# Key chunks marked ahead, edge rows loaded two steps ahead, and tables and edge values built in a later stage: a graph network on one core

## The chip, the core and the metric

The kernel runs on one core of a Trainium2 chip. TensorE multiplies matrices, VectorE and ScalarE work on element-wise operations, GpSimd (Pool) does some of these and issues indirect DMAs, SyncE (SP) issues the other DMAs. Each engine runs its own list of instructions in order and waits on semaphores for the others. The metric is the device time of one execution in microseconds; lower is better.

## What is computed

A graph of 6250 nodes with 64 features and 200000 edges, sorted by their target, goes through four layers; behind each stands a layer norm of the sum of input and output.

```python
# h: nodes x 64; _segment_sum adds the rows of all edges of one target
x = _layernorm(x + _L0_gnn_ref(x, src, dst, L0_gnn_W, L0_gnn_b))       # mean of h[src], [h, mean] @ W.T + b
x = _layernorm(x + _L1_gnn_ref(x, edge_weight, src, dst))              # two weighted, normalised propagations, mean of three
x = _layernorm(x + _L2_gnn_ref(x, edge_weight1, src, dst, ...))        # per edge: relu([h[src], h[dst], e] @ W1 + b1) @ W2 + b2, summed
x = _layernorm(x + _L3_gnn_ref(x, edge_index, ...))                    # two SAGE convolutions, 64 -> 128 -> 64
```

## The kernel before

The nodes are 50 blocks of 125. The kernel runs six passes (L0, L1A, L1B, L2, L3A, L3B) behind a setup; what matters here are these stages.

- **Keys** (from 223 us). The edges of a target node stand in up to 64 slots of node_rows, five blocks to a chunk, ten chunks. VectorE's `keys()` marks the slots of a chunk that no edge fills (L1887 and L1890) and raises far_rdy; TensorE turns the chunk by 60 small matmuls into PSUM (L1298, two sets of banks) and raises keys_ps; VectorE splits the turned weights into three bf16 pieces (L1898 to L1906) and raises keys_dve, and ScalarE takes the other turned values (keys_act). TensorE may turn chunk c once keys_act and keys_dve have reached c - 1. At the same time Pool splits x into bf16 pieces, ten times five blocks (L570 to L578, parts_rdy), and then issues 50 indirect gathers of wend (L916) and builds some tables (L949 to L954).
- **Build** (304 to 1203 us). For each of the 50 blocks VectorE makes one-hot operands (L1928, L1931, L1935), TensorE multiplies them (`build_block`, L1333) into one block of a dense matrix of edge counts and one of edge weights, ScalarE moves these out of PSUM, and SP stores them to a_counts and a_weights. From block 1 on TensorE also multiplies the block of counts built just before with the pieces of x (`low_dense`, L1306); ahead of block 1 it therefore waits for all ten counts of parts_rdy.
- **Tables and e, then L0** (1203 to 1304 us). SP loads the 200000 values e (`load_e`) when the build's last product is done. VectorE's `sort_tables()` waits for them, splits them in three bf16 pieces (L570 to L578 on 128 x 1564 elements) and fills constant tables for the sort (L2156 to L2168). Then L0's node steps run, five blocks a group. SP stores the pieces (`store_e`) behind the first loads of L1A.
- **L1A and L1B** (1304 to 2205 us). TensorE multiplies the dense weights, which SP loads block by block (`load_a`, L696), with the nodes (L1381). Between these it helps VectorE sort the edges of 30 of the 50 blocks by source (`weights_pass`: sort_runs, sort_ranks, sort_half), and the sorted edges are stored to sorted_edges and sorted_slots.
- **L2** (2205 to 3660 us). 60 chunks, six to a group. Per chunk Pool gathers source rows of the 20 blocks that weren't sorted (L943, eleven indirect DMAs), and TensorE works on a unit of the 30 sorted blocks: SP loads the unit's rows (`load_unit`: keys broadcast into hot_p and hot_q, three copies each, and slot_key per block, two copies), VectorE turns the keys into one-hots (`unit_hots`, L2285), and the slot keys too (`unit_slot_hots`, L2296), TensorE multiplies (L1591, L1594) and collects (L1562). In a step c VectorE does, in this order: hot (L2303, once in three steps), unit_hots(c+1), local_keys (L2310), unit_slot_hots(c), slots_of(c+1) (L2317), arrive(c) (L2324), and once a group the layer norm.

The order on each engine is that of the code as written; there is no scheduler between.

## Time and profile before

| | us |
|---|---|
| three runs, median | 4172.37 |
| lowest and highest of them | 4167.35 and 4187.42 |
| the profiled execution, device time | 4169.51 |
| its span from first to last instruction | 4167.7 |

| engine | busy us | share of the span |
|---|---|---|
| TensorE (PE) | 3327.7 | 80% |
| VectorE (DVE) | 2259.8 | 54% |
| GpSimd (POOL) | 1055.1 | 25% |
| ScalarE (ACT) | 1010.8 | 24% |

The mean granted clock of TensorE was 0.867 of full speed. Busy shares are means over all stages. An operation costs time only where it stands in the chain of work that ends last, so the table says little of a single edit; what an engine waits for in the stage of the edit says more.

### The profile page before, as it was taken

How to read it: one execution, taken by the hardware profiler on the slowest of the kernel's cores; microseconds unless marked ns; L12 is line 12 of the kernel's file. 1: busy time of each engine (PE TensorE's matmuls, PEld its weight loads, DVE VectorE, ACT ScalarE, POOL GpSimd, SP SyncE). 2: the span in 40 equal slices, each digit the busy share in tenths (PEclk: the TensorE clock that was granted, in tenths of full speed). 3: DMA queues.
4: the chain of work that ended last, by engine and by line, in shares of the span. 5: the costliest groups of instructions: out<-in, count | busy, mean ns of one | idle time of the engine just before them, and what ended most of it. 6: DMA issues, size and time to landing. Idle time of an engine off the chain costs nothing.

```text
span 4167.7 us, 127249 instructions
## 1 busy us (share of the span) xinstructions
PE 3327.7 (80%) x56384; PEld 3037.2 (73%) x56384; DVE 2259.8 (54%) x3169; ACT 1010.8 (24%) x2184; POOL 1055.1 (25%) x932
## 2 busy tenths in 40 slices
PE   0849999999966988888883777777667777789899
PEld 0748999999956888888882656556556555688899
DVE  8955777676757777777774334434434343421122
ACT  0016777777740000000000111111111111100000
POOL 5575000000000000000005555455545554401100
PEclk9978999999977999999995777777777777799999
DMA  4316777777773999888872333333333433277797
GB/s 123 94 28 204 280 280 283 264 281 275 280 289 152 396 396 383 354 349 351 363 319 85 110 97 106 94 97 114 100 91 95 119 96 96 82 298 291 266 381 317
DMA packets 285690, 904.35 MB, mean 217 GB/s; under 512 B 97944, under 2 KB 162702, under 8 KB 256850
## 3 DMA queue, kind: packets, MB, share of 16 engines
q1 hardware_dynamic: 235802, 857.37, 53.4%
q0 software_dynamic: 35520, 36.44, 6.1%
q8 instruction: 420, 6.88, 0.7%
q10 hardware_dynamic: 13832, 2.70, 0.3%
q14 instruction: 116, 0.95, 0.1%
HBM read 644.17 MB, written 252.83 MB: 215 GB/s over the span
## 4 chain that ended last, share of the span: by engine, by line
PE 57%; issue 17%; DVE 13%; DMA 6%; DVEq 2%; another core or an unknown queue 2%; ACT 1%; SPq 1%; POOLq 1%; POOL 0%; ACTq 0%
PE ps L1333 13%; PE ps L1562 9%; PE ps L1381 6%; PE ps L1306 5%; PE ps L1376 5%; PE ps L1591 5%; DMA stream<-a_weights 4%; PE ps L1594 4%; PE ps L1557 3%; PE ps L1484 2%; DVE operand_room L2218 2%; DVE operand_room L2235 1%; DMA a_counts<-stream 1%; DVEq L2243 1%
## 5 line engine op out<-in xcount | busy, mean ns | idle before, releaser
L943 POOL DMA_INDIRECT stream<-table,stream x660 | 763.7, 1157 | 2467.6 <-DMA stream<-dst_run 1827.2
L1333 PE MATMUL ps<-operand_room 64*128 64x50 bf16 (+1 forms) x18750 | 640.8, 221 | 28.8 <-issue 16.3
L1333 PEld LDWEIGHTS ps<-operand_room 64*128 64x128 bf16 x18750 | 616.0, 163 | 57.8 <-issue 22.6
L1381 PE MATMUL ps<-stream,node_room 125*64 125x125 f32 x10000 | 573.2, 275 | 51.4 <-DMA stream<-a_weights 44.4
L1381 PEld LDWEIGHTS ps<-stream,node_room 125*64 125x64 f32 x10000 | 551.1, 139 | 61.5 <-DMA stream<-a_weights 49.5
L1054 ACT CAST stream<-ps 128x500 bf16<-128x500 f32 (+2 forms) x700 | 431.2, 633 | 215.1 <-PE ps L1333 168.2
L1054 ACT COPY stream<-ps 128x500 f32<-128x500 f32 (+2 forms) x700 | 422.4, 619 | 0.0
L1181 ACT ACTIVATE node_room<-ps 128x320 f32<-128x320 f32 x300 | 131.5, 438 | 994.0 <-remote 657.1
L1376 PE MATMUL ps<-operand_room,stream 125*125 125x192 bf16 x3750 | 322.8, 248 | 4.4 <-POOLq L579 4.4
L1591 PE MATMUL ps<-operand_room,stream 125*128 125x64 bf16 x3000 | 254.8, 205 | 84.0 <-issue 74.4
L1376 PEld LDWEIGHTS ps<-operand_room,stream 125*125 125x125 bf16 x3750 | 317.8, 138 | 4.6 <-POOLq L579 4.6
L1562 PE MATMUL ps<-node_room 128*64 128x125 f32 x2400 | 269.7, 310 | 64.3 <-issue 42.6
L1594 PE MATMUL ps<-edge_room,stream 128*128 128x64 bf16 x3000 | 251.0, 205 | 74.6 <-issue 73.9
L1935 DVE TENSOR_TENSOR operand_room<-operand_room,node_room 128x2400 bf16<-128x2400 bf16 x200 | 280.3, 1402 | 0.0
L1591 PEld LDWEIGHTS ps<-operand_room,stream 125*128 125x128 bf16 x3000 | 179.4, 105 | 138.2 <-issue 135.5
L1928 DVE TENSOR_TENSOR operand_room<-high_iota,node_room 128x800 bf16<-128x800 bf16 x200 | 115.1, 575 | 279.5 <-PE ps L1333 262.4
L1306 PE MATMUL ps<-edge_room,stream 125*125 125x192 bf16 x2500 | 258.8, 256 | 0.7 <-ACT stream L1054 0.5
L1562 PEld LDWEIGHTS ps<-node_room 128*64 128x64 f32 x2400 | 173.0, 150 | 115.3 <-issue 82.9
L2296 DVE TENSOR_TENSOR node_room<-slot_f,stream 128x625 f32<-128x625 f32 x240 | 182.4, 806 | 124.9 <-remote 82.9
L1594 PEld LDWEIGHTS ps<-edge_room,stream 128*128 128x128 bf16 x3000 | 183.0, 106 | 90.9 <-issue 90.4
L1931 DVE TENSOR_TENSOR operand_room<-low_iota,operand_room 128x2000 bf16<-128x2000 bf16 x200 | 239.0, 1195 | 0.0
L1306 PEld LDWEIGHTS ps<-edge_room,stream 125*125 125x125 bf16 x2500 | 220.4, 141 | 7.9 <-ACT stream L1054 0.7
(292 smaller groups left out, 4211.1 us busy)
## 6 DMA issues: line engine op xcount, KB each, us to landing
stream<-a_weights SPq DMA_DIRECT2D x100, 3125.0 KB, 13.9
a_weights<-stream SPq DMA_DIRECT2D x500, 312.5 KB
stream<-a_counts SPq DMA_DIRECT2D x100, 1562.5 KB, 8.9
a_counts<-stream SPq DMA_DIRECT2D x500, 156.2 KB
stream<-sorted_edges SPq DMA_DIRECT2D x80, 781.2 KB
node_room<-sorted_edges SPq DMA_DIRECT2D x40, 781.2 KB
stream<-dst_run SPq DMA_DIRECT2D x20, 1031.2 KB
stream<-table,stream POOLq DMA_INDIRECT x660
```

The source lines that it names most:

```text
L943: pool.indirect_dma_start(emsg[s][:, t, :], None, tables[L2][:, :], bass.IndirectOffsetOnAxis(src_t[j % 3][:, at:at + 1], 0))\
L1054: ins = act.copy(place, psum)
L1306: ins = pe.matmul(ps_low[jj % 2][0:Q, :], h_of[0:Q, h, :], parts[L0][h // PART][0:Q, h % PART, :], start=h == 0, stop=h == NPP - 1)
L1333: ins = pe.matmul(out if step == 0 else out[:, 1:2], low[s][rows_a, :, t], planes[s][rows_a, t // TI, what, :, t % TI], start=step == 0, s ...
L1376: ins = pe.matmul(ps_sum[SUM_BANK[MATRIX[k]][b]][0:Q, 0:3 * D], a[0:Q, h, :], parts[k][h // PART][0:Q, h % PART, :], start=h == 0, stop=h ...
L1381: ins = pe.matmul(ps_sum[SUM_BANK[MATRIX[k]][b]][half:half + D, 0:Q], tab_in_of(k)[0:Q, h, :], a[0:Q, h, :], start=h < 2, stop=h >= NPP - 2)
L1562: return pe.matmul(sums[half * D:(half + 1) * D, m * Q:(m + 1) * Q], rows_of, hots, start=first, stop=last)
L1591: pe.matmul(ps_unit[w % URING][:, m * D:(m + 1) * D], hot_p[c % HRING][0:Q, some], pparts[0:Q, lo + m, v * D:(v + 1) * D], start=v == 0, s ...
L1594: ins = pe.matmul(ps_unit[w % URING][:, m * D:(m + 1) * D], hot_q[c % HRING][:, some], qparts[:, PE_BLOCKS[b], v * D:(v + 1) * D], start=F ...
L1931: v.tensor_tensor(low[s][:, 0:Q, :], low_iota[:, 0:Q, :], lo_key[:, at].unsqueeze(1).to_broadcast([P, Q, BT]), ALU.is_equal)
L1935: v.tensor_tensor(planes[s][:, :, 1:4], planes[s][:, :, 0:1].to_broadcast(shape), w_key[:, at_w].unsqueeze(3).to_broadcast(shape), ALU.mul ...
L2296: v.tensor_tensor(unit_slot[w % SRING][:, 0:hi - lo, :], slot_f[:, 1:Q + 1].unsqueeze(1).to_broadcast(shape), slot_key[b % 2][:, lo:hi].un ...
```

## The change

It touches three places. TensorE's, ScalarE's and Pool's lists of instructions stay as they are; VectorE's and SP's change.

First, in `keys()` the marking and the split are two functions, and chunk c+1 is marked before chunk c is split. keys_dve is raised by the second operation of the split, the last one that reads PSUM, instead of after all five.

Second, in L2 slot_key has three copies instead of two, and its load raises the same semaphore as the loads of the rows (unit_in, now three instead of two). slot_in is gone, and so are SP's waits on unit_hot and unit_slots; what is left is the wait on unit_ps for the copy that TensorE has read. VectorE's unit_hots(c+1) stands behind arrive(c).

Third, `sort_tables()` runs at the head of L1A instead of ahead of L0, and the split of e is out of it and stands in L1A behind the work of group 1. SP's store_e stands behind the loads of group 3.

```diff
@@ keys
-                for c in range(KCH):
+                def mark_far(c):
                     if c % KG == 0:
                         v.wait_ge(node_in[c // KG], 16 * KG * KC)
...
+                def split_weights(c):
                     v.wait_ge(keys_ps, c + 1)
...
-                    v.tensor_tensor(rest[0], psum, part[0], ALU.subtract)
+                    v.tensor_tensor(rest[0], psum, part[0], ALU.subtract).then_inc(keys_dve, 1)
...
-                    v.sem_inc(keys_dve, 1)
+                for c in range(KCH + 1):
+                    if c < KCH:
+                        mark_far(c)
+                    if c:
+                        split_weights(c - 1)
@@ load_unit (SP)
-                if u >= 2:
-                    sp.wait_ge(unit_hot, u - 1)
                 if u >= HRING:
                     sp.wait_ge(unit_ps, SUB_AT[u - HRING + 1])
...
-                        if b:
-                            sp.wait_ge(unit_slots, LAST_SUB[b - 1] - (NPP // SUB - 1) + 1)
-                        sp.dma_start(slot_key[b % 2], slots_d[b]).then_inc(slot_in, 16)
+                        sp.dma_start(slot_key[b % 3], slots_d[b]).then_inc(unit_in[u % HRING], 16)
@@ unit_hots, unit_slot_hots (VectorE)
-                    v.wait_ge(unit_in[u % 2], 48 * sum(len(PIECES[m]) for m in range(u % 2, u + 1, 2)))
+                    v.wait_ge(unit_in[u % HRING], 16 * sum(LOADS[m] for m in range(u % HRING, u + 1, HRING)))
...
-                        v.wait_ge(slot_in, 16 * (b + 1))
@@ the steps of L2 (VectorE)
-                    if 0 <= c + 1 < NCH:
-                        unit_hots(c + 1)
...
                         arrive(c)
+                    if 0 <= c + 1 < NCH:
+                        unit_hots(c + 1)
@@ sort_tables, weights_pass, run (VectorE)
-                v.wait_ge(e_moved, 16)
-                split(v, [e_pieces[:, i, :] for i in range(3)], e_all[:, :], e_all[:, :], e_split)
                 v.wait_ge(tables_rdy, 4)
...
+                    if k == L1A and g == 1:
+                        v.wait_ge(e_moved, 16)
+                        split(v, [e_pieces[:, i, :] for i in range(3)], e_all[:, :], e_all[:, :], e_split)
...
-                    sort_tables()
...
+                        if k == L1A:
+                            sort_tables()
@@ run (SP)
-                            if k == L1A:
-                                store_e()
                             load_sort(first // 2 * 3 + 2)
                             for g in range(1, GROUPS):
                                 load_a(k, g)
+                                if k == L1A and g == 3:
+                                    store_e()
```

In the keys VectorE's list before is this; the first number of a row is the line, and what stands in brackets is the semaphore it waits on:

```order
L1887 TENSOR_TENSOR stream<-slot_f,deg 125x320 [waits node_in0]
L1890 SCALAR_TENSOR_TENSOR stream<-stream 125x320
L1898 CAST node_room<-ps 128x160x2 [waits keys_ps]
L1900 TENSOR_TENSOR stream<-ps,node_room 128x320
L1902 CAST node_room<-stream 128x160x2
L1904 TENSOR_TENSOR stream<-stream,node_room 128x320
L1906 CAST node_room<-stream 128x160x2
L1887 TENSOR_TENSOR stream<-slot_f,deg 125x320
L1890 SCALAR_TENSOR_TENSOR stream<-stream 125x320
L1898 CAST node_room<-ps 128x160x2 [waits keys_ps]
```

The second pair of marking operations now stands ahead of the first wait on keys_ps (L1878 and L1881 are the old L1887 and L1890, L1891 is the old L1898):

```order
L1878 TENSOR_TENSOR stream<-slot_f,deg 125x320 [waits node_in0]
L1881 SCALAR_TENSOR_TENSOR stream<-stream 125x320
L1878 TENSOR_TENSOR stream<-slot_f,deg 125x320
L1881 SCALAR_TENSOR_TENSOR stream<-stream 125x320
L1891 CAST node_room<-ps 128x160x2 [waits keys_ps]
L1893 TENSOR_TENSOR stream<-ps,node_room 128x320
L1895 CAST node_room<-stream 128x160x2
L1897 TENSOR_TENSOR stream<-stream,node_room 128x320
L1899 CAST node_room<-stream 128x160x2
L1878 TENSOR_TENSOR stream<-slot_f,deg 125x320 [waits node_in1]
```

So each split has the marking of the next chunk ahead of it, and the wait for the next nodes (node_in1) too.

Between the build and L0, VectorE's list before has the split of e and the tables between the last reduction of the build (L1941) and the first addition of L0 (L2353):

```order
L1941 TENSOR_REDUCE node_room<-ps 125x64 [waits dense_done] x2
L570 CAST edge_room<-edge_room 128x1564 [waits e_moved]
L572 TENSOR_TENSOR edge_room<-edge_room 128x1564
L574 CAST edge_room<-edge_room 128x1564
L576 TENSOR_TENSOR edge_room<-edge_room 128x1564
L578 CAST edge_room<-edge_room 128x1564
L2156 CAST junk<-junk 128x128 [waits tables_rdy]
```

Now nothing stands between (L1939 and L2350 are these two lines):

```order
L1939 TENSOR_REDUCE node_room<-ps 125x64 [waits dense_done] x2
L2350 TENSOR_TENSOR node_room<-xcur,rows 125x3200
L2004 TENSOR_TENSOR cat<-node_room,dinv 125x5x64
L2005 COPY cat<-xcur 125x5x64
L2004 TENSOR_TENSOR cat<-node_room,dinv 125x5x64 [waits turned]
```

The wait on e_moved and the five split operations are found further on, in L1A, and the tables just ahead of the first sort.

In the first steps of L2 VectorE's list before has the one-hots of unit 1 (the L2285 that waits on unit_in1) ahead of the slot one-hots of unit 0 (L2296):

```order
L2285 TENSOR_SCALAR stream<-stream,node_f 125x3200 [waits unit_in0]
L2285 TENSOR_SCALAR stream<-stream,next_of 125x3200
L2310 TENSOR_SCALAR stream<-stream 128x33 [waits run_in0]
L2317 TENSOR_TENSOR stream<-slot_f,stream 128x1375
L2285 TENSOR_SCALAR stream<-stream,node_f 125x3200 [waits unit_in1]
L2285 TENSOR_SCALAR stream<-stream,next_of 125x3200
L2296 TENSOR_TENSOR node_room<-slot_f,stream 128x625 [waits slot_in] x4
L2296 TENSOR_TENSOR cat<-slot_f,stream 128x625 [waits slot_in]
L2317 TENSOR_TENSOR stream<-slot_f,stream 128x1375
L2324 TENSOR_TENSOR stream<-stream 128x704 [waits q_used,got0]
```

Now they stand behind the first arrive (L2284, L2294, L2315 and L2322 are the old L2285, L2296, L2317 and L2324):

```order
L2308 TENSOR_SCALAR stream<-stream 128x33 [waits run_in0]
L2315 TENSOR_TENSOR stream<-slot_f,stream 128x1375
L2284 TENSOR_SCALAR stream<-stream,node_f 125x3200 [waits unit_in0]
L2284 TENSOR_SCALAR stream<-stream,next_of 125x3200
L2294 TENSOR_TENSOR node_room<-slot_f,stream 128x625 x4
L2294 TENSOR_TENSOR cat<-slot_f,stream 128x625
L2315 TENSOR_TENSOR stream<-slot_f,stream 128x1375
L2322 TENSOR_TENSOR stream<-stream 128x704 [waits q_used,got0]
L2284 TENSOR_SCALAR stream<-stream,node_f 125x3200 [waits unit_in1]
L2284 TENSOR_SCALAR stream<-stream,next_of 125x3200
```

The slot one-hots and the slots of the next chunk moved ahead of the wait on unit_in1, and arrive too, which waits for Pool's gather (got0).

## Rows read from the trace of the kernel before

**Rows 1.** The page's part 4, the chain that ended last, by engine.

```profile
PE 57%; issue 17%; DVE 13%; DMA 6%; DVEq 2%; another core or an unknown queue 2%; ACT 1%; SPq 1%; POOLq 1%; POOL 0%; ACTq 0%
```

**Rows 2.** Timeline of DVE in the keys: start, duration (us), operation, [idle before <-releaser].

```profile
223.23 0.49 DVE L1887 TENSOR_TENSOR stream<-slot_f,deg 125x320 f32<-125x320 f32 x1 [1.14 <-issue]
...
228.87 0.49 DVE L1898 CAST node_room<-ps 128x320 bf16<-128x320 f32 x1 [4.48 <-PE ps L1298]
...
231.41 0.49 DVE L1887 TENSOR_TENSOR stream<-slot_f,deg 125x320 f32<-125x320 f32 x1
...
303.78 0.33 DVE L1906 CAST node_room<-stream 128x320 bf16<-128x320 f32 x1
```

**Rows 3.** Timeline of PE: first matmuls of blocks 1, 4 and 5 of the build.

```profile
322.33 3.29 PE L1333 MATMUL ps<-operand_room 64*128 64x100 bf16 x96 [0.66 <-DVE operand_room L1935]
...
392.45 3.26 PE L1333 MATMUL ps<-operand_room 64*128 64x100 bf16 x96
...
409.50 3.21 PE L1333 MATMUL ps<-operand_room 64*128 64x100 bf16 x96
```

**Rows 4.** Timeline of POOL: last split operation, first and last of 50 wend gathers.

```profile
292.33 0.45 POOL L578 CAST edge_room<-total 125x320 bf16<-125x320 f32 x1
293.80 1.22 POOL L916 DMA_INDIRECT wend<-running_w,end_i  x1 [1.02 <-issue]
...
387.00 1.21 POOL L916 DMA_INDIRECT wend<-running_w,end_i  x1 [0.30 <-issue]
```

**Rows 5.** Timeline of all engines at 389 us, of which one DVE and one POOL row.

```profile
388.91 1.29 DVE L1931 TENSOR_TENSOR operand_room<-low_iota,operand_room 128x2000 bf16<-128x2000 bf16 x1
...
389.11 1.16 POOL L954 TENSOR_SCALAR_AFFINE_SELECT junk<-junk 128x25 f32<-128x25 f32 x1
```

**Rows 6.** Timeline of DVE from the end of the build to L0.

```profile
1203.06 0.36 DVE L1941 TENSOR_REDUCE node_room<-ps 125x64 f32<-125x192 f32 x1 [4.53 <-PE ps L1306]
1219.39 0.98 DVE L570 CAST edge_room<-edge_room 128x1564 bf16<-128x1564 f32 x1 [15.97 <-DMA edge_room<-e_run]
...
1226.31 0.23 DVE L2156 CAST junk<-junk 128x128 bf16<-128x128 f32 x1
...
1229.30 3.49 DVE L2353 TENSOR_TENSOR node_room<-xcur,rows 125x3200 f32<-125x3200 f32 x1
```

**Rows 7.** Timeline of DVE in L1A (two rows); windows: PE, PEld, DVE, ACT, POOL, PEclk, DMA, GB/s.

```profile
1312.27 0.38 DVE L2215 TENSOR_REDUCE operand_room<-ps 128x50 bf16<-128x100 f32 x1 [4.07 <-PE ps L1474]
...
1385.58 2.37 DVE L2241 TENSOR_TENSOR operand_room<-operand_room 128x4250 bf16<-128x4250 bf16 x1 [2.35 <-PE ps L1484]
...
1250.00:1300.00 50.00, 25.22 (x111) 22.16 (x110) 34.36 (x84) 6.33 (x15) 0.00 (x0) 0.50 0.00 1
```

**Rows 8.** Timelines of DVE and PE at the start of L2, one row each.

```profile
2266.02 1.27 DVE L2285 TENSOR_SCALAR stream<-stream,node_f 125x3200 bf16<-125x3200 bf16 x1 [19.31 <-DMA stream<-sorted_edges]
...
2269.24 1.51 PE L1562 MATMUL ps<-node_room 128*64 128x125 f32 x10 [15.40 <-DVE node_room L2296]
```

**Rows 9.** Waits of DVE, 2240 to 3622 us: us in total, times, longest.

```profile
DVE stream L2285 <- DMA stream<-sorted_edges: 241.1, 34, 19.3
```

**Rows 10.** Pool's gathers of L2: the page's group, the line's durations, timeline rows.

```profile
L943 POOL DMA_INDIRECT stream<-table,stream x660 | 763.7, 1157 | 2467.6 <-DMA stream<-dst_run 1827.2
...
L943 POOL DMA_INDIRECT stream<-table,stream x660: 952/958/5160, 2217.4 to 3620.6; - x165
...
2834.48 1.05 DVE L2285 TENSOR_SCALAR stream<-stream,node_f 125x3200 bf16<-125x3200 bf16 x1 [8.78 <-DMA stream<-sorted_edges]
...
2834.85 1.76 POOL L943 DMA_INDIRECT stream<-table,stream  x1 [0.30 <-issue]
2836.92 1.40 POOL L943 DMA_INDIRECT stream<-table,stream  x1 [0.30 <-issue]
```

**Rows 11.** Timelines of DVE and PE in a tight step, one row each.

```profile
2848.98 0.89 DVE L2324 TENSOR_TENSOR stream<-stream 128x704 f32<-128x704 f32 x1
...
2855.96 0.22 PE L1591 MATMUL ps<-operand_room,stream 125*128 125x64 bf16 x2
```

More of the change, by code:

```diff
@@ L110, in build_program @@
                        for b, lo, hi in spans for h in range(2) if lo < (h + 1) * HALF and hi > h * HALF])
-    PIECE_AT = [sum(len(now) for now in PIECES[:c]) for c in range(NCH + 1)]
+    LOADS = [sum(3 + (h == 0 and lo == 0) for b, h, lo, hi in now) for now in PIECES]
     UNIT = max(sum(hi - lo for b, lo, hi in now) for now in SUBS)
@@ L497, in build_program @@
         slot_kept = sem("slot_kept")
-        slot_in = sem("slot_in")
-        unit_in = [sem(f"unit_in{s}") for s in range(2)]
+        unit_in = [sem(f"unit_in{s}") for s in range(HRING)]
         unit_hot = sem("unit_hot")
@@ L596, in pieces_out @@
             return moves
-        LAST_SUB = [max(SUB_AT[c] + n for c in range(NCH) for n, now in enumerate(SUBS[c]) if now[0] == b)
-                    for b in range(NPE)]
         def turn_of(k, mode):
```

11 lines of the change are left out of this document (5 added, 6 removed).

## The prediction

> **What bounds the kernel now.** I read the chain of waits first, since it says which engine ends last: more than half of it is TensorE, a sixth is issue, and only 13% is VectorE [rows 1]. An edit to VectorE's program is therefore worth something only where TensorE, or a whole stage, stands behind VectorE. So I went to the timelines of the three places that the diff touches, and looked there at what ends the idle time of the engine that is late.
>
> In the **keys** (223 to 304 us) TensorE and VectorE take turns. VectorE marks a chunk and waits 4.48 us until TensorE has turned it, splits the result, and only then marks the next one [rows 2]. Ten chunks take 303.78 + 0.33 - 223.23 = 80.9 us, 8.1 us each, of which 231.41 - 228.87 = 2.54 us is the split. The build follows: its block 1 starts 18.2 us after the last key (322.33 against 304.11) [rows 2, 3].
>
> Between the **build and L0** VectorE has nothing to do but the split of e, which waits 15.97 us for the load of e; after it come the tables, and the first operation of L0 starts at 1229.30, 25.9 us after the last one of the build [rows 6]. L0 itself hangs on VectorE's node steps, so these are microseconds of the span.
>
> In **L2** VectorE waits 241.1 us for rows from sorted_edges in the 1382 us that I looked at [rows 9], which looks like the largest prize. It isn't on the path: in a step of the tightest kind VectorE is through with arrive at 2849.87 and TensorE starts the unit that the next rows feed at 2855.96, 6.1 us later [rows 11]; most other steps leave more. Only at the start of L2 does TensorE stand for it: 15.40 us, while the keys of unit 1 wait 19.31 us for their rows ahead of unit 0's slot one-hots in VectorE's order [rows 8].
>
> **Part A, keys marked a chunk ahead.** Nothing is added: twenty marking operations move forward and one increment moves three operations ahead. With chunk c+1 already marked, TensorE turns it while VectorE splits c. The larger of the two sets the pace: TensorE's 4.48 us, or VectorE's 3.7 us (2.54 for the split, 1.15 for the marking pair, what lies between 223.23 and 228.87 without the wait) [rows 2]. Ten chunks then take 10 x 4.48 + 3.7 = 48.5 us and end at about 272, 32 us sooner; by VectorE's pace alone it would be 264.
>
> That is not the gain, because another wait becomes late. Block 1 of the build needs the pieces of x that Pool splits. Pool ends them at 292.78 and then issues fifty gathers of wend, until 388.21 [rows 4]. Today block 1 starts 29.5 us after those pieces. With keys that end at 272 block 0 would be through at 272 + 18.2 = 290, so block 1 starts with Pool's pieces and no sooner. The gathers behind them also cost: blocks that run beside them take (392.45 - 322.33) / 3 = 23.4 us, a block after them 17.05 us [rows 3]. Today three blocks run beside the gathers; started 29.5 us sooner, four do, since 4 x 23.4 = 93.5 us against 94.4 us of gathers. Block 5 would then start at 292.8 + 93.5 + 0.5 = 386.8 against 409.50: 22.7 us sooner, if Pool's splits are as fast as before.
>
> They won't be quite. Pool's splits, which ran beside a VectorE that mostly waited, now run beside the one-hot operations of block 0. The nearest row is at the end of the gathers: Pool's L954, only 128 x 25 elements, begins at 389.11 while VectorE's L1931 runs, and ends 0.07 us after it, having taken 1.16 us [rows 5]. Bounds: no delay, or every one-hot operation of block 0, about 20 us, added to Pool. Pool has some 20 us of work left at 272 and each takes turns with VectorE, so I take half, 10 us. The gain of part A is 22.7 - 10 = 12.7 us, with 2 and 22.7 as ends.
> The Trainium skill, page "SBUF — State Buffer", section "Who interferes with whom", says that a VectorE instruction with two SBUF inputs contends with a GpSimd instruction that reads SBUF, and that the lock is exclusive for the whole instruction. L954 ending with L1931 agrees with it; by the rule alone the delay would be the 20 us end and the sum 10 us smaller.
>
> **Part B, rows two steps ahead in L2.** The work is the same: 120 one-hot operations, the same loads, one semaphore fewer. The keys of unit c+1 move from the head of the step to behind arrive(c). On SP, row loads lose two waits and keep the one on TensorE's third-last unit, so that loads queued behind them on SP also leave sooner.
> At the start of L2 unit 0's slot one-hots no longer stand behind the rows of unit 1: up to 15.4 us [rows 8]. But Pool has been gathering since 2217.4 [rows 10], and beside gathers TensorE ran at 17.05 / 23.4 = 0.73 of its pace in the build [rows 3], so the work brought forward runs slowly, and the rows of unit 1 land when they did. I take half of the wait, 7 us; ends 5 and 15.4.
> In the other 58 steps I count nothing: what shortens is a wait that stands off the path [rows 9, 11]. The cover has a price if lost: behind arrive the two keys take 2.1 us, and at a group's first step L2303 takes 1.3 us too, together 3.4 of the 6.1 us between 2849.87 and 2855.96 [rows 11].
> What could cost there is Pool. A gather is eleven issues, 660 / 60, with a median of 0.958 us each; the mean is 1.157, so something holds some of them up already. Where VectorE's L2285 ran at 2834.48, the issue beside it took 1.76 us and the next, beside the second of the pair, 1.40 [rows 10]: 0.80 + 0.44 = 1.2 us more per pair. Laying all 60 pairs against all 60 gathers, 49 gathers meet such a pair today; put behind arrive, 57 pairs would fall into a gather. That is 8 to 11 new meetings, 11 x 1.2 = 13 us if all of it lay on the path; I take 0, since what a gather gives is due two chunks later, and keep +13 as an end.
> The same page says in its part on peak rates that a VectorE operation in a two-port mode locks GpSimd out from writing descriptors. The rows agree; the rule by itself would make the sum 13 us smaller.
>
> **Part C, tables and split of e.** L0 starts behind the last operation of the build: 1229.30 - 1203.5 = 25.8 us sooner [rows 6]. The tables, 1229.30 - 1226.31 = 3.0 us, come back at the head of L1A, where VectorE waits 4.07 us for TensorE's first sort [rows 7]: nothing. The split, 1226.31 - 1219.39 = 6.9 us, comes back behind group 1 of L1A. VectorE's idle time about there is 2.35 us, so 6.9 - 2.4 = 4.5 us goes into the chain of sorts that TensorE waits for [rows 7]. Net -21.3 us; ends -25.8 (all hidden) and -15.9 (none of the 9.9 us hidden). SP's store of the e pieces moves behind the fourth group's loads of the same DMA-bound pass: the same bytes, nothing. Would L1A only wait for its matrices? No: from 1250 to 1300 the DMA engines stand still (share 0.00) with its first loads in place [rows 7], so it can start at about 1278.
>
> **The sum.** The profiled execution took 4169.5 us (span 4167.7), 2.9 us under the median. 4169.5 - 12.7 - 7 - 21.3 = 4128.5, so **about 4129 us**.
>
> **Rivals.**
> 1. All three gains come whole: Pool isn't slowed, the split is hidden, L2 starts 15 us sooner: 4169.5 - 22.7 - 15.4 - 25.8 = 4106. For it: Pool's pieces may be done before VectorE's one-hots of block 0 have got far, since only some 20 us of either overlap. Against it: [rows 5].
> 2. Part A does not do what it says in the span: Pool's splits are pushed back by all of block 0's one-hots, or the keys keep their pace because something else than VectorE's marking holds TensorE. Then A gives 2 or nothing and the split and L2's start their small ends: 4169.5 - 2 - 5 - 16 = 4146.
> 3. Slower: the keys behind arrive lengthen every gather. Price: 1.2 us more on each of 58 gathers, on top of what the pairs cost today (a pair may cost more at a gather's head, where arrive and L2317 already hold Pool, than at its tail), with TensorE crawling for as long: 70 us, 4129 + 70 = 4199. It decides from 41 / 58 = 0.7 us per step. For it: 57 of 60 gathers are met at the head. Against it: 49 are met now, and the steps that weren't are the minority.
>
> **Chances.** Forecast (4115 to 4137) 0.5; rival 1 0.15; rival 2 0.2; rival 3 0.05; a part of rival 3's cost or of another in the build, 4152 to 4170, 0.1. Half a per cent, about what a measurement of this kernel can tell from no change, is 21 us: faster means under 4151, slower over 4193. Faster 0.5 + 0.15 + most of rival 2 (0.15) = 0.80, less a little for what I haven't seen: 0.78; same 0.17; slower 0.05. The range takes in the forecast, most of rival 1 and rival 2: 4103 to 4162.
>
> **What would show it.** In the changed profile VectorE's last key operation should end near 272 (264 to 280), Pool's first gather of wend should begin between 294 and 314 and tell its delay, and block 5 of the build should start about 94 us after that. L0's first addition should follow the build's last reduction within 0.2 us, with no 16 us wait for the load of e. In L1A the split should stand between two sorts, with some 4 us more of TensorE's wait there. In L2 TensorE's 15.40 us wait should be gone, VectorE's wait for rows should be near zero, and the steps should take as long as before; if instead the mean of Pool's issues in L2 rises by over 0.06 us (0.7 us over eleven), rival 3 is at work. I'd be wrong above all if the pace of the keys stays at 8 us, or if gathers of wend reach further into the build than four blocks.

## The result, and the profile after

| | before | after |
|---|---|---|
| median of ten runs each, us | 4184.44 | 4058.71 |
| lowest and highest, us | 4167.35 to 4192.28 | 4030.06 to 4077.22 |
| the profiled execution, us | 4169.51 | 4066.33 |
| its span, us | 4167.7 | 4064.6 |
| its mean granted clock | 0.867 | 0.873 |

The ratio is 0.9707, with an interval from 0.9676 to 0.9738: the kernel is 2.9% faster, and the time lies below the predicted range of 4103 to 4162 us. To see where it came from, follow one event after another through the two profiles:

| event | before | after | sooner by |
|---|---|---|---|
| last key operation ends (VectorE) | 304.11 | 270.25 | 33.9 |
| Pool's splits of x end | 292.78 | 304.34 | -11.6 |
| block 1 of the build starts | 322.33 | 304.44 | 17.9 |
| block 5 of the build starts | 409.50 | 407.86 | 1.6 |
| last reduction of the build starts | 1203.06 | 1198.82 | 4.2 |
| first addition of L0 starts | 1229.30 | 1199.10 | 30.2 |
| first gather of L2 is issued | 2217.4 | 2193.7 | 23.7 |
| gather 4 (from 0) is issued | 2300.10 | 2277.54 | 22.6 |
| gather 58 is issued | 3582.57 | 3478.91 | 103.7 |

Up to gather 4 some 23 us are won, and 81 us in the 54 steps of L2 behind it, 23.75 us a step before and 22.25 after. That is the part to which the prediction gave nothing.

**Keys and build.** VectorE's last key operation (answers to [rows 2]):

```profile
269.49 0.76 DVE L1899 CAST node_room<-stream 128x320 bf16<-128x320 f32 x1
```

Pool's last split and its first gather of wend ([rows 4]):

```profile
303.89 0.45 POOL L577 CAST edge_room<-total 125x320 bf16<-125x320 f32 x1
305.35 1.22 POOL L908 DMA_INDIRECT wend<-running_w,end_i  x1 [1.02 <-issue]
```

TensorE in block 1 and from the start of block 4 on ([rows 3]):

```profile
304.44 3.39 PE L1325 MATMUL ps<-operand_room 64*128 64x100 bf16 x86 [13.09 <-POOLq L578]
...
311.35 1.02 PE L1325 MATMUL ps<-operand_room 64*128 64x100 bf16 x19
312.71 0.51 PE L1325 MATMUL ps<-operand_room 64*128 64x100 bf16 x8 [0.34 <-issue]
313.47 0.41 PE L1325 MATMUL ps<-operand_room 64*128 64x50 bf16 x5 [0.26 <-issue]
...
388.50 2.86 PE L1325 MATMUL ps<-operand_room 64*128 64x100 bf16 x77
...
395.13 3.25 PE L1325 MATMUL ps<-operand_room 64*128 64x100 bf16 x96
```

The keys end where they were expected. Block 1 now waits 13.09 us for Pool, and blocks 1 to 3 take (388.50 - 304.44) / 3 = 28.0 us each beside the gathers of wend. A block's matmuls come in groups of up to 96, and a group stands in one row where nothing breaks it, as at 395.13, behind the last gather of wend. Beside the gathers many groups fall into rows of 5 to 30 matmuls with 0.2 to 0.4 us of idle time on "issue" between them (TensorE waits there for nothing that the profile shows). The kernel before has such broken rows beside its gathers too.

**Build to L0, and L1A.** VectorE ([rows 6] and [rows 7]):

```profile
1198.82 0.36 DVE L1939 TENSOR_REDUCE node_room<-ps 125x64 f32<-125x192 f32 x1 [4.50 <-PE ps L1298]
...
1199.10 3.48 DVE L2350 TENSOR_TENSOR node_room<-xcur,rows 125x3200 f32<-125x3200 f32 x1
...
1347.94 2.36 DVE L2237 TENSOR_TENSOR operand_room<-operand_room 128x4250 bf16<-128x4250 bf16 x1
1350.42 0.98 DVE L569 CAST edge_room<-edge_room 128x1564 bf16<-128x1564 f32 x1
...
1357.34 2.37 DVE L2237 TENSOR_TENSOR operand_room<-operand_room 128x4250 bf16<-128x4250 bf16 x1
```

Nothing stands between the build and L0 any more, and the split of e stands between two sorts of L1A.

**L2.** Pool's issue in one step, with columns as in [rows 10], then what TensorE did behind it:

```profile
2829.21 2.18 POOL L935 DMA_INDIRECT stream<-table,stream  x1 [6.37 <-PE ps L1554]
2831.70 1.95 POOL L935 DMA_INDIRECT stream<-table,stream  x1 [0.30 <-issue]
2833.95 1.33 POOL L935 DMA_INDIRECT stream<-table,stream  x1 [0.30 <-issue]
...
2837.03 0.95 POOL L935 DMA_INDIRECT stream<-table,stream  x1 [0.30 <-issue]
...
2844.58 0.95 POOL L935 DMA_INDIRECT stream<-table,stream  x1 [0.30 <-issue]
```

```profile
2838.35 0.19 PE L1586 MATMUL ps<-edge_room,stream 128*128 128x64 bf16 x1 [0.50 <-issue]
...
2841.26 0.47 PE L1549 MATMUL ps<-edge_room,stream 128*128 128x64 bf16 x5 [0.94 <-issue]
...
2847.00 0.77 PE L1549 MATMUL ps<-edge_room,stream 128*128 128x64 bf16 x10 [1.04 <-issue]
```

Pool's first issues are long; VectorE's slots_of, arrive and keys run beside them. The later ones take 0.95 us and start 0.30 us after the one before has ended. Up to about 2838 TensorE works without a break. Then it issues four or five matmuls, stands still for about 1 us with nothing to wait for ("issue"), and so on, until 2847.00, 1.5 us after Pool's last issue is over (2845.53). I call this the crawl below. No load of instructions is on its way then: from 2836 to 2848 us the DMA engines move packets of the program's own DMAs alone. Before, the crawl is the same, only longer: Pool's gather runs from 2823.54 to 2839.59, and TensorE's rows with gaps of 1.08 to 1.13 us stand at 2831.63, 2834.49 and 2837.34.

TensorE's waits over L2, in us in total, times and longest, of before (2294.5 to 3649 us):

```profile
PE ps L1594 <- issue: 133.0, 236, 1.8
PE ps L1591 <- issue: 128.0, 228, 1.8
PE ps L1562 <- issue: 45.3, 127, 1.1
...
PE ps L1557 <- issue: 18.0, 47, 1.0
```

and of after (2271.9 to 3544 us; L1586, L1583, L1554 and L1549 are these lines):

```profile
PE ps L1549 <- issue: 117.3, 209, 1.1
PE ps L1586 <- issue: 62.8, 105, 1.9
PE ps L1583 <- issue: 62.2, 113, 1.2
PE ps L1554 <- issue: 45.9, 111, 1.2
```

The idle time of this kind falls from 324.3 to 288.2 us, which is 36 us of the 82 by which this stretch is shorter; on the units' two lines alone it falls from 261 to 125 us, and most of that returns on L1549 (18.0 to 117.3). TensorE's busy time for the same matmuls falls as well, by 43 us, from 999.1 to 956.3. Yet Pool's issues got longer, as the page's group of Pool's gathers shows (busy us in total, mean ns of one; 1157 before [rows 10]):

```profile
L935 POOL DMA_INDIRECT stream<-table,stream x660 | 799.8, 1212 | 2324.8 <-DMA stream<-dst_run 1800.6
```

So a gather takes longer and the step that holds it is shorter. As the prediction counted, the pair of keys meets 57 gathers in place of 49; it also meets them sooner, in the median 2.3 us behind a gather's first issue in place of 8.2. The experiments go after that.

### The profile page after: what moved, and what is told of

Read it like the earlier page. It is cut to its first block, busy times and chain, and to the rows that moved or that the text cites. A ratio compares the mean times of both kernels' runs of the same rounds, so it can differ in the third digit from the quotient of the medians.

```text
span 4064.6 us, 126925 instructions
## 1 busy us (share of the span) xinstructions
PE 3294.2 (81%) x56384; PEld 3032.6 (75%) x56384; DVE 2265.9 (56%) x3169; ACT 1010.8 (25%) x2184; POOL 1095.3 (27%) x932
## 4 chain that ended last, share of the span: by engine, by line
PE 58%; issue 17%; DVE 11%; DMA 5%; POOL 2%; DVEq 2%; POOLq 2%; another core or an unknown queue 1%; ACT 1%; SPq 1%; ACTq 0%
PE ps L1325 14%; PE ps L1554 10%; PE ps L1373 6%; PE ps L1298 6%; PE ps L1368 5%; PE ps L1583 4%; PE ps L1549 4%; DMA stream<-a_weights 4%; PE ps L1586 4%; PE ps L1476 2%; DVE operand_room L2214 2%; POOL stream L915 2%; DVE operand_room L2231 1%; DVEq L2239 1%
## 5 line engine op out<-in xcount | busy, mean ns | idle before, releaser
L935 POOL DMA_INDIRECT stream<-table,stream x660 | 799.8, 1212 | 2324.8 <-DMA stream<-dst_run 1800.6
L1549 PE MATMUL ps<-edge_room,stream 128*128 128x64 bf16 x1980 | 168.9, 239 | 158.4 <-issue 117.9
L2294 DVE TENSOR_TENSOR node_room<-slot_f,stream 128x625 f32<-128x625 f32 x240 | 183.8, 810 | 181.5 <-remote 157.7
L1549 PEld LDWEIGHTS ps<-edge_room,stream 128*128 128x128 bf16 x1980 | 142.1, 160 | 190.3 <-issue 165.8
L1583 PE MATMUL ps<-operand_room,stream 125*128 125x64 bf16 x3000 | 230.1, 200 | 60.6 <-issue 60.0
L1586 PE MATMUL ps<-edge_room,stream 128*128 128x64 bf16 x3000 | 229.6, 199 | 57.0 <-issue 56.9
L1583 PEld LDWEIGHTS ps<-operand_room,stream 125*128 125x128 bf16 x3000 | 169.6, 102 | 102.4 <-issue 99.3
L1554 PE MATMUL ps<-node_room 128*64 128x125 f32 x2400 | 229.9, 296 | 16.2 <-issue 12.5
```

The source lines that it names most:

```text
L935: pool.indirect_dma_start(emsg[s][:, t, :], None, tables[L2][:, :], bass.IndirectOffsetOnAxis(src_t[j % 3][:, at:at + 1], 0))\
L1549: ins = pe.matmul(ps_q[:, t * D:(t + 1) * D], hots[:, :, at], qparts[:, POOL_BLOCKS[i], v * D:(v + 1) * D], start=v == 0, stop=v == 2)
L1554: return pe.matmul(sums[half * D:(half + 1) * D, m * Q:(m + 1) * Q], rows_of, hots, start=first, stop=last)
L1583: pe.matmul(ps_unit[w % URING][:, m * D:(m + 1) * D], hot_p[c % HRING][0:Q, some], pparts[0:Q, lo + m, v * D:(v + 1) * D], start=v == 0, s ...
L1586: ins = pe.matmul(ps_unit[w % URING][:, m * D:(m + 1) * D], hot_q[c % HRING][:, some], qparts[:, PE_BLOCKS[b], v * D:(v + 1) * D], start=F ...
```

## The experiments

Each ratio is to the kernel before on the same chip. The columns step, gather and gap are means over the 54 steps from gather 4 to gather 58 of the profiled execution: from the first issue of one gather to that of the next, from the first issue to the end of the last, and what is left.

| run | ratio (95%) | median, us | step | gather | gap |
|---|---|---|---|---|---|
| before | | 4184.44 | 23.75 | 15.66 | 8.09 |
| after | 0.9707 (0.9676, 0.9738) | 4058.71 | 22.25 | 16.34 | 5.91 |
| e7, keys alone | 0.9961 (0.9942, 0.9981) | 4169.08 | 23.76 | 15.71 | 8.05 |
| e8, tables alone | 0.9945 (0.9922, 0.9967) | 4159.59 | 23.75 | 15.71 | 8.04 |
| e1, after, keys of L2 at the head | 0.9830 (0.9792, 0.9868) | 4109.05 | 23.43 | 15.82 | 7.62 |
| e2, after, old waits on SP | 0.9713 (0.9669, 0.9757) | 4062.88 | 22.24 | 16.34 | 5.90 |
| e3, before, multiplications | 0.9742 (0.9691, 0.9793) | 4072.82 | 21.99 | 16.26 | 5.73 |
| e4, before, reduction | 1.0001 (0.9979, 1.0023) | 4179.97 | 23.79 | 15.65 | 8.13 |
| e5, before, fills ahead of issue 2 | 0.9673 (0.9649, 0.9697) | 4047.35 | 21.35 | 17.95 | 3.40 |
| e6, before, fills ahead of issue 9 | 0.9739 (0.9718, 0.9760) | 4077.94 | 22.05 | 17.59 | 4.46 |
| e9, before, fills ahead of issue 0 | 1.0109 (1.0073, 1.0144) | 4225.12 | 24.50 | 14.93 | 9.57 |
| e10, after, fills ahead of issue 2 | 0.9584 (0.9529, 0.9639) | 4019.94 | 21.54 | 18.15 | 3.40 |
| e11, after, four single fills | 0.9349 (0.9323, 0.9376) | 3910.52 | 19.67 | 19.37 | 0.30 |
| e12, after, hot sooner | 0.9630 (0.9600, 0.9660) | 4024.21 | 21.37 | 16.59 | 4.78 |
| e13, after, wend spread | 0.9586 (0.9569, 0.9604) | 4048.45 | 22.26 | 16.44 | 5.82 |
| e14, e12 + e13 + three fills | 0.9083 (0.9064, 0.9102) | 3838.89 | 19.03 | 18.72 | 0.30 |
| e15, e12 + e13 + four fills | 0.9186 (0.9166, 0.9205) | 3882.36 | 19.67 | 19.37 | 0.30 |

The kernel before has another median on each chip: 4176.75 us beside e1 to e4, 4183.10 beside e5 to e8, 4179.02 beside e9 to e12 and 4225.69 beside e13 to e15. So ratios are compared, not medians. Between the kernel after, measured beside a kernel before of 4184.44 us, and e13 to e15, ratios and medians differ by 1%.

### The parts of the change

**e7** is the kernel before with the first part of the diff alone, **e8** with the third alone; their edits are the parts of that diff. **e1** is the kernel after with the keys of L2 put back; loads stay two ahead:

```diff
                     if 0 <= c + 1 < NCH:
+                        unit_hots(c + 1)
+                    if 0 <= c + 1 < NCH:
                         local_keys(c + 1)
...
                         arrive(c)
-                    if 0 <= c + 1 < NCH:
-                        unit_hots(c + 1)
```

**e2** is the kernel after with SP's waits put back:

```diff
+                if u >= 2:
+                    sp.wait_ge(unit_hot, u - 1)
...
+                        if b:
+                            sp.wait_ge(unit_slots, LAST_SUB[b - 1] - (NPP // SUB - 1) + 1)
                         sp.dma_start(slot_key[b % 3], slots_d[b]).then_inc(unit_in[u % HRING], 16)
```

> The changed kernel with one line moved back: in L2 VectorE's unit_hots(c+1) stands at the head of the step again, as in the kernel before; SP's row loads still go two steps ahead. Between the two profiles L2 lost about 81 us, in its steady steps alone (23.4 to 21.9 us a step). Theory PLACE: the key one-hots behind arrive hold Pool's first gather issues, in microseconds in which TensorE still runs freely, and so shorten the stretch in which TensorE crawls beside the gather (10.1 us a step before, 7.3 after): without them L2 goes back, ratio to the kernel before about 0.990, step about 23.4 us. Theory LOADS: rows that are in place earlier make the step shorter: the ratio stays at 0.971, step about 21.9 us.

> The changed kernel with SP's two waits put back (row loads of unit u wait for unit_hot u-1, slot keys for unit_slots): loads go one step ahead as before, while unit_hots stays behind arrive. PLACE: the gain of L2 stays, ratio about 0.971, step about 21.9 us. LOADS: it goes, ratio about 0.990, step 23.4 us. If both are needed, both this and the run with the keys at the head come out near 0.990.

> Part A alone in the kernel before: chunk c+1 marked ahead of the split of chunk c, keys_dve raised by the second operation. The prediction said -12.7 us (ratio 0.997). The profile of the changed kernel has the end of the build 4.2 us sooner (ratio 0.999). Keys should end near 270, block 1 of the build start near 304 and the build end 4 to 13 us sooner.

> Part C alone in the kernel before: tables at the head of L1A, the split of e behind group 1 of L1A, the store behind the loads of group 3. The prediction said -21.3 us (ratio 0.995). The profile of the changed kernel gains 26.4 us up to the start of L1A and loses 6.9 up to the first gather of L2, so -19.5; L2 should keep the time of the kernel before, with a step of 23.75 us.

Alone, the keys give 0.4% and the tables 0.55% (some 16 and 23 us); neither moves L2's step. The old waits of SP cost nothing. The place of the keys in VectorE's order is worth 0.983 against 0.9707, 1.2%, some 51 us. The profiled execution has 23.43 against 22.25 us a step, but it is the slowest of e1's five (4141.24 us, median 4109.05). Between e1 and what the first and third part give together (0.9961 x 0.9945 = 0.9906) 0.8% is left, some 32 us. Only the loads two ahead and the third copy of slot_key stand between the two; e1's step is 0.3 us shorter than that of the kernel before, and why isn't settled, since e2 finds nothing in the waits.

### What helps about operations behind arrive

The next two add work to the kernel before, in VectorE's order right behind arrive, and change no value: **e3** three multiplications by 1.0 of a table that L2 uses no more, **e4** a reduction of the same table.

```diff
+                        flat = low_iota.rearrange("p c t -> p (c t)")[0:Q]
+                        for _ in range(3):
+                            v.tensor_scalar(flat, flat, 1.0, None, ALU.mult)
+                            v.drain()
```

```diff
+                        v.tensor_reduce(gmax[0:Q, 0:1], low_iota.rearrange("p c t -> p (c t)")[0:Q], AX.X, ALU.max)
+                        v.drain()
```

> The kernel before, with work added: behind arrive VectorE multiplies a bf16 table that L2 doesn't use (128 x 2048) by 1.0 in place, three times, some 2 us a step of the same kind of operation as the key one-hots. Nothing else is touched. PLACE: Pool's first issues are held as in the changed kernel, so the kernel gets faster by adding work: up to 80 us, ratio 0.98 (0.975 to 0.99). LOADS: 2 us more on VectorE, which is off the path in most steps: ratio 1.000 to 1.01.

> The control for the run with the added multiplications: the kernel before, with one reduction of the same table (128 x 2048, some 2 us) behind arrive, an operation that writes one column only. Both theories: ratio 1.000, within 0.5%; a gain here would say that it is VectorE's time behind arrive, and not what the operation does to Pool, that counts.

Three useless multiplications (0.69 us each) make the kernel before 2.6% faster, without any part of the change; the reduction, 2.29 us of VectorE's time, does nothing. The difference shows in Pool's group of gathers on the pages of e3 and e4, in this order:

```profile
L943 POOL DMA_INDIRECT stream<-table,stream x660 | 800.3, 1213 | 2340.4 <-DMA stream<-dst_run 1834.9
```

```profile
L943 POOL DMA_INDIRECT stream<-table,stream x660 | 762.7, 1156 | 2483.0 <-DMA stream<-dst_run 1837.3
```

Multiplications lengthen the issues to the 1212 ns of the kernel after; the reduction leaves them at 1156. So it isn't the rows and not VectorE's time that help; what goes with the gain is that Pool's issues are held up.
The Trainium skill, page "SBUF — State Buffer", section "Who interferes with whom", names `tensor_scalar` among the VectorE operations that can lock GpSimd out from writing descriptors and `tensor_reduce` as one that never does on trn2; the two means agree. The page tells of such locks as a cost; here the measurement says a gain.

### Pool held by itself

If held issues are what helps, Pool can do it without VectorE: two fills of that table, 1.97 us together, among the eleven issues of each gather of the kernel before. **e5** puts them ahead of issue 2, **e6** ahead of issue 9, **e9** ahead of issue 0.

```diff
                     for t in range(CHUNK):
+                        if t == 2:
+                            for n in range(2):
+                                pool.wait_ge(tables_rdy, 4 + 2 * c + n)
+                                pool.memset(low_iota.rearrange("p c t -> p (c t)").bitcast(F32), 0.0).then_inc(tables_rdy, 1)
```

> The kernel before; Pool itself fills a table that L2 doesn't use (128 x 1024 f32) twice between the second and the third issue of every gather, some 2 us, and VectorE does nothing more. Theory HELD: what counts is only that Pool's issues are held early in a gather, since TensorE crawls from about the fourth issue to the last one; then this gains like VectorE's added multiplications, ratio 0.97 to 0.985, step about 22.3 us instead of 23.75. Rival KIND: it is what VectorE's two operations do otherwise, and a longer gather is just longer: ratio 1.00 to 1.03.

> As the run with Pool held early, but the two fills stand between the ninth and the tenth issue. HELD: the stretch in which TensorE crawls gets 2 us longer; between the runs so far a step changed by half of what the crawl changed, so 1 to 1.5 us a step, 60 to 90 us, ratio 1.015 to 1.02. KIND: the same ratio as with Pool held early.

> The kernel before, the two fills on Pool now ahead of the first issue of every gather. The run with Pool held late (ratio 0.974) refuted the theory that only the head of a gather counts: a hold of 2 us early or late helps. New theory PACE: TensorE has some work in store when Pool begins to issue, uses it up in 4 to 9 us and then crawls until Pool pauses; a pause among the issues lets the store fill again, a pause when it is already full gives nothing. A hold ahead of the first issue only makes the gap between two gathers longer: ratio 0.995 to 1.01, step 23.5 to 24.0 us. Rival LATER: gathers that simply begin later, or end later, suit the rest better (less beside the row loads): ratio 0.97 to 0.98 as with the other holds.

Ahead of issue 2 the fills give 3.3%, as much as the whole change; ahead of issue 9 they give 2.6%, where the theory called HELD wanted a loss. Ahead of issue 0, where there is no run of issues to break, the same 1.97 us cost 1.1%, as PACE says and LATER doesn't. Pool in a step of e6:

```profile
2797.60 0.95 POOL L947 DMA_INDIRECT stream<-table,stream  x1 [0.30 <-issue]
2798.56 1.97 POOL L945 MEMSET low_iota<- 128x1024 f32 x2
2800.69 1.14 POOL L947 DMA_INDIRECT stream<-table,stream  x1 [0.15 <-issue]
```

and TensorE at that time:

```profile
2798.70 0.32 PE L1595 MATMUL ps<-operand_room,node_room 125*128 125x64 bf16 x3 [1.04 <-issue]
2800.10 0.32 PE L1598 MATMUL ps<-edge_room,node_room 128*128 128x64 bf16 x3 [1.08 <-issue]
2800.35 1.51 PE L1566 MATMUL ps<-node_room 128*64 128x125 f32 x10
2801.80 0.34 PE L1595 MATMUL ps<-operand_room,stream 125*128 125x64 bf16 x3
```

TensorE crawls until the pause; from 2800.10, 1.5 us into it, it runs again, and Pool's next issue does not stop it at once. So the theory that stood, called PACE in the expectations: while Pool issues without a break, TensorE gets its work from something that runs out after some microseconds and then trickles in, three to five matmuls every 1.4 us; a pause of Pool fills it again. What that something is, no run shows.

What TensorE did in the 54 steps, in us, with the mean granted clock:

| run | 54 steps | idle on "issue" | busy | clock |
|---|---|---|---|---|
| before | 1282.5 | 314.6 | 940.6 | 0.75 |
| after | 1201.4 | 277.9 | 898.9 | 0.76 |
| e1 | 1265.3 | 284.4 | 949.7 | 0.75 |
| e3 | 1187.3 | 244.3 | 905.8 | 0.77 |
| e4 | 1284.4 | 316.8 | 941.4 | 0.76 |
| e5 | 1153.0 | 240.9 | 899.5 | 0.79 |
| e6 | 1190.8 | 260.7 | 907.8 | 0.77 |
| e9 | 1323.1 | 349.7 | 948.1 | 0.75 |

Held issues save idle time, 54 to 74 us in e3, e5 and e6; the control e4 saves none, and e9 adds 35 us. That this idle time belongs to the gathers shows in the kernel before: every stop on "issue" of over 0.3 us, 277.7 of the 314.6 us, begins at least 4.1 us behind a gather's first issue and ends at most 1.9 us behind its last one.

The change itself saves 37 us of idle time and 42 us of busy time for the same matmuls. Three profiles of the old L2 (before, e7, e8) against three of the new one (after, e2, e13) give nearly the same, 30 and 48 us. In e1's profile the idle time hardly returns (7 us); what returns is busy time (51 us). So less than half of the change's gain in L2 is time in which TensorE stood still. How much of the rest is the higher clock, and how much that fewer rows are broken up, was not separated.

### The same on the kernel after

**e10** is e5's edit on the kernel after. **e11** has four single fills, ahead of issues 3, 5, 7 and 9. **e12** has no fill: VectorE's hot stands one step sooner, so that L1549, which waits 20.1 us for it in L2 of the kernel after, finds it ready:

```diff
+                hot(0)
                 for c in range(FIRST, NCH + NORM_STEP + 1):
                     k, g = c % CPG, c // CPG
-                    i = (c + 2) // CPB
-                    if (c + 2) % CPB == 0 and 0 <= i < NPO:
-                        hot(i)
...
                         unit_hots(c + 1)
+                    i = (c + 3) // CPB
+                    if (c + 3) % CPB == 0 and 0 <= i < NPO:
+                        hot(i)
```

> The changed kernel with the two fills on Pool between the second and third issue. If VectorE's keys behind arrive and Pool's own pause do the same thing, the second pause adds less than the first: step 22.25 to about 21, ratio to the kernel before 0.955 to 0.965 (the changed kernel has 0.971, the kernel before with this pause 0.967, of which keys and tables would take another 0.009). LATER gives the same; if the gain comes from the keys alone, 0.971.

> The changed kernel with four single fills on Pool, of about 1 us each, ahead of the fourth, sixth, eighth and tenth issue of every gather. PACE: pauses spread over the gather leave less crawling than one pause: below the run with one pause of 2 us, ratio 0.945 to 0.96, until the gather fills the step (11 issues of 1.26 us and 4 us make 18 to 20 us of a step of 21). LATER: as with one pause, or slower, since the gather ends 4 us later.

> The changed kernel with hot(i), VectorE's one-hots of 4224 target keys, moved from the head of a step to the end of the step before it, behind unit_hots and ahead of the layer norm. TensorE waits 20.1 us for it in the steady steps of the changed kernel (five waits of 4 us, at ends of groups) and 18.2 us once at the start of L2. It is also an operation that holds Pool, 1.3 us in every third step, now at the head of a gather. Expected: those five waits go, 10 to 20 us, ratio 0.966; if the hold matters as well, 0.96.

On the kernel after the two fills still give some 1.3%, less than on the kernel before; that fits with VectorE's keys already holding the first issues. Four fills, spread over the gather, give far more: a step of 19.67 us, and the gap between gathers is gone. How much of that is the spreading and how much the two fills more was not separated. Pool in e11:

```profile
2802.52 1.13 POOL L939 DMA_INDIRECT stream<-table,stream  x1 [0.30 <-issue]
2803.65 0.97 POOL L937 MEMSET low_iota<- 128x1024 f32 x1
2804.79 0.96 POOL L939 DMA_INDIRECT stream<-table,stream  x1 [0.17 <-issue]
```

TensorE's longest waits in it, from 2300 to 3300 us, are now for VectorE's keys (L2289 ends unit_hots; DVEq is VectorE's own list of waits) and for hot:

```profile
PE ps L1587 <- DVEq L2289: 81.0, 27, 9.8
PE ps L1553 <- DVE stream L2305: 54.5, 8, 7.0
```

so a fourth of these pauses may be one too many. e12 gives 0.8%, some 32 us: more than L1549's wait for hot. In the rest TensorE's idle time on "issue" over the 54 steps is 264.3 us in place of 277.9; hot now runs behind the keys and beside Pool's issues (gather 16.59 us against 16.34). How much each is worth wasn't tested.

### The same in the build, and together

In the build Pool's fifty gathers of wend are one run of issues, beside which blocks take 28.0 us. **e13** issues one per block, once the block's first one-hots are ready:

```diff
                 for j in range(NPP):
+                    if mode == "linear":
+                        pool.wait_ge(ops_rdy, BPB * j + 1)
                     pool.indirect_dma_start(wend[0:Q, j:j + 1], None, running_w[:, :],
```

**e14** puts e12, e13 and three single fills (ahead of issues 3, 6 and 9) together, **e15** the same with e11's four.

> The changed kernel; Pool's fifty gathers of wend no longer run one after the other beside the first four blocks of the build: gather j waits for the first operands of block j, so that each stands alone with some 16 us of pause behind it. Theory PACE, at a second place: no crawling in the build, so each of the first blocks takes the 17 us of the later ones instead of 26 us (407.9 - 304.4 over four); block 5 starts near 304 + 4 x 17 = 373 and the build ends some 30 us sooner: ratio 0.963 to 0.965 (the changed kernel has 0.971). Rival BYTES: the crawl of L2 comes from the gathered rows (32 KB an issue, beside row loads) and has nothing to do with the build, whose gathers move 500 bytes each; its first blocks are slow for a reason of the start: block times as before, 0.971.

> Spread gathers of wend, hot(i) moved, and three single fills on Pool a gather (ahead of the fourth, seventh and tenth issue). If the three gains add: 0.971 - 0.008 (wend) - 0.008 (hot) - 0.033 (the four fills gave 0.036) = 0.92 to 0.935.

> As with three fills, with four (ahead of the fourth, sixth, eighth and tenth issue). With four fills alone the gather filled the step (19.4 of 19.7 us), so from there the gather is the bound and the fourth fill costs its 1.1 us where three are enough: within 1% of the run with three, on either side; PACE says slower if three fills leave no gap between gathers, faster if they leave one over 1 us.

In e13 block 5 starts at 376.2 us instead of 407.9, and from block 1's second group on 96 matmuls stand in one row (Pool, then TensorE):

```profile
306.83 1.21 POOL L910 DMA_INDIRECT wend<-running_w,end_i  x1 [0.30 <-issue]
323.58 1.27 POOL L910 DMA_INDIRECT wend<-running_w,end_i  x1 [15.55 <-DVE operand_room L1935]
```

```profile
311.02 3.27 PE L1327 MATMUL ps<-operand_room 64*128 64x100 bf16 x96
```

The same gathers move the same bytes there, only further apart, so in the build it is the run of issues, not the bytes. The profiled execution is 29.4 us shorter than that of the kernel after, about what block 5 gains (31.7); the ratio says 1.2%, some 50 us, but stands against the slower chip.

e14 is the fastest kernel found, 3838.89 us, 9.2% under the kernel before on its chip. Against the kernel after it is 6.4% by the two ratios (0.9083 / 0.9707) and 5.4% by the two medians, which come from different chips. A fourth fill costs 1.1%: with no gap left the gather itself is the step, and each fill adds to it. L2 in before, after and e14 (windows: PE, PEld, DVE, ACT, POOL busy us, then TensorE's granted clock, DMA share, GB/s):

```profile
2294.50:3649.00 1354.50, 999.14 (x14847) 799.38 (x14847) 563.51 (x692) 214.37 (x433) 706.87 (x616) 0.75 0.36 100
```

```profile
2271.90:3544.00 1272.10, 956.34 (x14848) 790.55 (x14847) 564.66 (x692) 214.97 (x433) 744.14 (x616) 0.76 0.39 106
```

```profile
2280.00:3300.00 1020.00, 846.22 (x13877) 708.67 (x13873) 534.54 (x649) 202.28 (x405) 862.97 (x752) 0.86 0.45 126
```

From after to e14 the granted clock, a mean of the stretch's time at 1.2 and at 2.4 GHz, rises from 0.76 to 0.86, and TensorE is busy for 83% of the time instead of 75%. What of e14's gain is crawl avoided and what is the faster clock that came with it was not separated.

## Why the prediction was wrong

**The step that failed** is part B's "In the other 58 steps I count nothing: what shortens is a wait that stands off the path". The first half holds: VectorE's wait for rows was off the path, and lifting SP's waits (e2) is worth nothing. What decides is what the moved keys do to Pool and, through Pool, to TensorE. I had seen the first half and given it the sign of a cost, with +13 us as an end and rival 3 at 70 us. The prediction's own marker nearly came out, the mean issue up by 0.055 us where 0.06 was named, a gather 0.68 us longer, and the step became 1.5 us shorter. Holding an issue is a gain here, since TensorE, which sets the step, crawls beside a run of unbroken issues: e3 shows it without the change (2.6%), e5, e6 and e9 without VectorE, and e4 shows that VectorE's time alone does nothing. Measured, where I counted nothing: -81 us in 54 steps. Putting the keys back (e1) returns 51 us by the ratios and 64 us (1.18 us a step) in its profiled execution; the rest is open. Of the 81 us, 37 are TensorE's idle time and 42 its busy time, so the crawl's stops alone do not make up the gain.

The rows to see it were there: TensorE ran at 0.73 of its pace beside gathers of wend [rows 3], a number that I used to count blocks and at the start of L2. I did not ask what L2's gathers do to the units in the other steps, and TensorE's 324 us of idle time on "issue" in L2 weren't looked at.

**Part A, keys and build.** Keys ended at 270.25 (forecast 272); Pool's splits took 11.6 us more (10). Block 1 starts with Pool's pieces, as said. But block 5 gained 1.6 us in place of 12.7, as blocks beside the gathers took 28.0 us, not 23.4. That pace differs from one execution to the next, and is worse with this part: 23.8 to 28.0 us a block in seven profiles with it (without e13 to e15), 21.0 to 23.4 in seven without. In e7 it was 23.8, and block 5 started at 396.6, 12.9 us sooner. The build's last reduction came 4.2 us sooner. In the same profiles build_block's last matmul stands at 1178.9 to 1197.0 us with this part and at 1190.9 to 1196.8 without it, 3 us apart in the mean; e7's timed runs give it 16 us. The term is somewhere between; it was within its ends of 2 and 22.7, and rival 2 in size was nearer to the profile of the kernel after. e13 shows what stood in the way.

**Part B, start of L2.** The wait of 15.40 us is gone from TensorE, and the gain is nil: from the first gather to gather 4 it takes 83.8 us against 82.7. In place of the wait TensorE crawls beside the four opening gathers; rows of the kernel after:

```profile
2240.94 0.21 PE L1583 MATMUL ps<-operand_room,stream 125*128 125x64 bf16 x1 [1.58 <-issue]
...
2254.43 0.22 PE L1586 MATMUL ps<-edge_room,stream 128*128 128x64 bf16 x1 [1.21 <-issue]
```

I had halved the gain for this cause (7 us); all of it went.

**Part C, tables and split of e.** L0 came sooner by 26.0 us beside the build's 4.2 (25.8 forecast), and up to the first gather of L2 6.5 us of it were given back (30.2 less 23.7) against 4.5. Net -19.5 by this, and e8's timed runs give 23 (forecast 21.3). One pair of profiles is a rough measure of the part given back: from L0's first addition to L2's first gather it takes 988 to 1004 us in seven profiles without this part and 995 to 1010 in ten with it, 5.3 us apart in the mean. This part was right in kind and size. One side remark was off: in the kernel after the DMA engines do not stand still ahead of L1A, their share from 1222 to 1272 us is 0.36:

```profile
1222.00:1272.00 50.00, 23.00 (x100) 20.33 (x100) 35.55 (x87) 6.46 (x16) 0.00 (x0) 0.50 0.36 153
```

**Rivals.** None named the gain. Rival 3 had the place right and the direction wrong. Without L2's steps the sum by measured terms is 4169.5 - 4.2 - 19.5 + 1.1 = 4146.9, inside the range; with -81 it is 4065.9, and the profiled execution took 4066.33. The terms are differences of the two profiles, so they must add up; they show where the time went, not why. Where the prediction says that a rule makes the sum smaller, it means the sum of the gains; the time would be longer.

## What to carry to other kernels

Where an engine idles on "issue", ask what another engine does just then: here most of the 324 us of TensorE's idle time on "issue" in L2 belonged to Pool's runs of indirect DMAs, and no semaphore told so. Indirect DMAs that have slack are worth trying spread out, with other work of Pool or a wait on the consumer's progress between them, up to the point where the gathers fill the step. And a contention that a prediction finds needs a sign before it gets a price: whom does the engine that is held up disturb while it runs?

## What was not expected of the hardware

- TensorE slows beside a run of GpSimd's indirect DMA issues: gaps mostly of 0.2 to 1.1 us after a few small matmuls. In L2 of the kernel before, the first gap of over 0.3 us begins 4.1 to 8.8 us into the run, and the last one ends at most 1.9 us after its last issue. In the build a block takes 21.0 to 28.0 us beside such a run, in place of 17.05 [rows 3]. A pause of 1.97 us lifts it (e6). What couples the two was not found.
- Useless work made the kernel faster: three multiplications by 1.0 in each step 2.6% (e3), two fills in each gather 3.3% (e5).
- Pool's fills of 128 x 1024 f32 take 0.97 us each; four of them per gather shorten the step by 2.58 us (22.25 to 19.67, e11).
